# Reordering the start of a chunked attention head: whose products go first on GpSimd

### What is the reference?

```python
q = silu(x @ Wq); k = l2_norm(silu(x @ Wk)); v = x @ Wv      # 16 heads of 8
f = sigmoid(x @ Wf1 @ Wf2)                                   # exp of log_sigmoid
a = k * (-sigmoid(x @ Wgamma)) * f
def step(S, inp):                                            # for each of 512 tokens
    S = S * f_t
    sab = a_t @ S
    S = S + k_t * (sab + v_t)
    o_t = q_t @ S
o = layernorm(o * sigmoid(x @ Wog1 @ Wog2)) * norm_w
x = x + o @ Wo
```

### What was edited?

GpSimd makes `products_a` of block 1 ahead of the output steps 2 and 3 of block 0. The rank additions of quarters 2 and 3 go from GpSimd to VectorE. TensorE opens the u banks before the first transposes; its k, q and norm passes of block 1 go behind the a·k passes of block 0; the passes for B come two chunks later in i = 0 and one later in i = 1. ScalarE takes the square root of the norms ahead of that of the variances, and normalises and copies the third and fourth quarter later; VectorE makes k of block 1 and the first four E2 later. Some banks and waits follow from that. Helpers that only wrap moved code are left out here.

```diff
-        turn_bank = [p1[0], p1[1], p2[0], p2[1], po[:, :, :].rearrange("p b t -> p (b t)"), p2[1],
-                     po[:, :, :].rearrange("p b t -> p (b t)"), po[:, :, :].rearrange("p b t -> p (b t)")]
+        flat_po = po[:, :, :].rearrange("p b t -> p (b t)")
+        turn_bank = [p1[0], p1[1], p2[0], p2[1], flat_po, flat_po, p2[1], p2[1]]
...
+        def late(i, part):
+
+            return {(0, "b"): 2, (1, "a"): 1, (1, "b"): 1}.get((i, part), 0)
...
             def q_pass(b):
-                if b == 1:
-                    pe.wait_ge(act1, act1_count(0, "f"))
-                if b >= 2:
+                if b in (1, 2):
+                    pe.wait_ge(act2, act2_count(b - 1, "pa2"))
+                if b > 2:
                     pe.wait_ge(act2, act2_count(b - 2, "og"))
...
             full_weights()
+            open_banks()
             turn(0)
             turn(1)
-            open_banks()
...
-                        if c == 0:
+                        if c == 0 and b != 1:
                             k_pass(b)
-                        if c == 1:
+                        if c == (5 if b == 2 else 1) and b != 1:
                             q_pass(b)
-                        if c == 3:
+                        if c == 3 and b != 1:
                             norm_pass(b, (0,))
                         if c == 4:
-                            norm_pass(b, (1, 2))
-                        if c == 5:
+                            if b == 1:
+                                k_pass(b)
+                                q_pass(b)
+                            norm_pass(b, range(4) if b == 1 else (1, 2))
+                        if c == 5 and b != 1:
                             norm_pass(b, (3,))
...
-                            if i == -1:
-                                turn(4)
-                                turn(5)
-                        if i == 0 and c in (10, 12):
+                        if i == 0 and c in (4, 7):
+                            turn(4 if c == 4 else 5)
+                        if i == 1 and c in (10, 12):
                             turn(6 if c == 10 else 7)
...
-                        if c == 2:
+                        if c == 2 + late(i, "a"):
                             pa13_pass(j)
-                        if c == 3:
+                        if c == 3 + late(i, "a"):
                             pa2_pass(j)
-                        if c == 4:
+                        if c == 4 + late(i, "b"):
                             pb2_pass(j)
-                        if c == 5:
+                        if c == 5 + late(i, "b"):
                             pb0_pass(j)
-                        if c == 6:
+                        if c == 6 + late(i, "b"):
                             pb13_pass(j)
...
-                        if c == 6 and i == -2:
-                            root(2, slice(8, 16))
-                        if c == 6 and i == -1:
-                            root(3, slice(16, 32))
-                        if c == 6:
+                        if c == (8 if b == 1 else 6):
                             wait(act, inv_spread, b)
                             function(ACT.Sqrt, norm[:, :, :].rearrange("p n h -> p (n h)"), p1[0][:, 0:4 * H], b, "norm")
+                        if c == 8 and i < 0:
+                            root(i + 4, slice(8, 16) if i == -2 else slice(16, 32))
...
-                        if c == 12 and i < 0:
-                            normalise(i + 3)
-                            columns(2 * i + 6)
-                            columns(2 * i + 7)
-                        if c == 8 and i == 0:
+                        if c == 12 and i == -2:
+                            normalise(1)
+                            columns(2)
+                            columns(3)
+                        if c == 1 and i == 0:
+                            normalise(2)
+                        if i == 0 and c in (4, 7):
+                            columns(4 if c == 4 else 5)
+                        if c == 7 and i == 1:
                             normalise(3)
-                        if c == 10 and i == 0:
-                            columns(6)
-                        if c == 12 and i == 0:
-                            columns(7)
+                        if i == 1 and c in (10, 12):
+                            columns(6 if c == 10 else 7)
...
                             spread_out(A, p1[1], 0, 2, -1.0).then_inc(act2, 1)
+                            if j == 0:
+                                silu_k(1)
+                                silu_q(1)
...
-            add_rank(2)
-            add_rank(3)
             for i in range(-2, NBK):
                 j, b = i + 1, i + 2
                 if exists(j):
-                    products_a(j, j % 2)
+                    if j != 1:
+                        products_a(j, j % 2)
                     products_b(j, j % 2)
                     start_Y(j, j % 2)
                     solve_Y(j, j % 2)
                     outputs(j, j % 2, (0, 1))
                 if exists(b):
                     gamma_f(b, b % 2)
+                if j == 0:
+                    products_a(1, 1)
                 if exists(j):
                     outputs(j, j % 2, (2, 3))
...
             statistics(2, (1,))
+            add_rank(2)
+            X_WIDE = {4: ((0, 0),), 5: ((0, 1),), 6: ((1, 0),), 7: ((1, 1),), 8: ((2, 0), (2, 1))}
+            X_DENSE = {5: ((0, 0),), 6: ((0, 1),), 7: ((1, 0), (1, 1)), 8: ((2, 0), (2, 1))}
+            E2_FIRST = {0: (), 1: (), 2: (), 3: (), 4: (), 5: (), 6: (0, 1), 7: (2, 3)}
...
-                        if NCH * i + c >= LAG:
-                            form_E2(NCH * i + c - LAG)
+                        for n in E2_FIRST.get(NCH * i + c, (NCH * i + c - LAG,)):
+                            form_E2(n)
...
-                        if c == 13:
+                        if c == 13 and b != 1:
                             make_k(b, b % 2)
+                        if c == 0 and b == 2:
+                            make_k(1, 1)
                         if c == 15:
                             if i == -2:
-                                dve.wait_ge(pool_added, 2)
+                                add_rank(3)
                                 statistics(3, (2, 3))
```

More of the change, by code:

```diff
@@ L941, in attention_core @@
         S = ps("ps_states", [P, SLOTS, HD, NB])
-        rank_step = sem("rank_step")
         rank_added = sem("last_rank_added")
-        pool_added = sem("last_rank_added_by_pool")
         measured = sem("rows_measured")
@@ L1100, in turn @@
                 pe.wait_ge(rows_ready, n // 2 + 1)
[L1101 to L1104, removed]
+                if n == 6:
+                    pe.wait_ge(act2, act2_count(2, "pb13"))
+                if n in (5, 7):
+                    pe.wait_ge(cols_ready, n)
                 for j in range(4):
@@ L1154, in pa13_pass @@
             def pa13_pass(j):
-                pe.wait_ge(cols_ready, 4 if j == 0 else 6)
+                pe.wait_ge(cols_ready, 4 if j < 3 else 8)
                 if j:
@@ L1162, in pa2_pass @@
             def pa2_pass(j):
-                if exists(j + 1):
+                if j == 0:
+                    pe.wait_ge(act1, act1_count(0, "f"))
+                elif j == 1:
+                    pe.wait_ge(act2, act2_count(0, "og"))
+                elif exists(j + 1):
                     pe.wait_ge(act1, act1_count(j + 1, "q"))
@@ L1175, in pb0_pass @@
                 pe.wait_ge(act2, act2_count(j, "pa2"))
+                if j in (0, 1):
+                    pe.wait_ge(act1, act1_count(j + 1, "q"))
                 mm(p1[1][:, :], hs, flat(pb[0][:, :, :])).then_inc(pass2, 1)
@@ L1208, in collect @@
                     if h == 0:
-                        pe.wait_ge(cols_ready, 8)
+                        pe.wait_ge(cols_ready, 6)
                         wait(pe, o_read, i)
@@ L1325, in x_to_bank, with silu_k, silu_q, spread_norms @@
                 nc.scalar.activation(pc[m % 2][:, :, :, :], Xs[:, h, :, :, lo:lo + 2 * C], ACT.Copy).then_inc(x_in, 1)
+            def silu_k(b):
+                wait(act, k_made, b)
+                function(ACT.Silu, flat(kraw[:, :, :]), p1[0][:, :], b, "k")
+                act.wait_ge(act1, act1_count(b, "k"))
+                nc.scalar.activation(flat(k2[:, :, :]), flat(kraw[:, :, :]), ACT.Square).then_inc(k2_ready, 1)
+            def silu_q(b):
+                wait(act, ZO_ready, b - 1)
+                function(ACT.Silu, flat(q[:, b % 2]), p1[1][:, :], b, "q")
+            def spread_norms(b):
+                act.wait_ge(inv_ready, b + 1)
+                if b:
+                    act.wait_ge(pass1, pass1_count(b - 1, "kinv"))
+                src = norm[:, :, :].rearrange("p n (h o) -> p (n h) o", o=1).broadcast_to([P, 4 * H, HD])
+                nc.scalar.activation(inv[:, :, :].rearrange("p n (h k) -> p (n h) k", k=HD), src, ACT.Copy).then_inc(inv_spread, 1)
             def root(n, s):
@@ L1385, in _ @@
```

(46 more changed lines are left out.)

### What did one profiled run look like?

The page is one execution under the profiler, slowest core; times in us unless marked ns, Lnnn a source line. Parts: engine busy times, 40 slices in busy tenths (PEclk is TensorE's granted clock), DMA queues, the critical chain, the costliest instruction groups (busy, mean ns, idle before and its releaser), DMA issues. The chain is left out here.

```text
span 804.3 us, 9139 instructions
## 1 busy us (share of the span) xinstructions
PE 568.4 (71%) x2735; PEld 397.0 (49%) x2735; DVE 461.1 (57%) x1183; ACT 310.9 (39%) x610; POOL 559.2 (70%) x574
## 2 busy tenths in 40 slices
PE   4706999995366678787787877786780069999950
PEld 3603777774234345454444445564670047777740
DVE  6695212113663388888888888999869412121134
ACT  3512232262258474554636453431241022232620
POOL 1777776556179979899998989926306777775562
PEclk9999999998578789999999999999955579999985
DMA  9923444551403122404040413220201135456417
GB/s 309 402 89 116 149 149 148 182 156 35 112 0 72 46 65 54 105 13 118 1 117 8 111 39 80 60 59 0 80 26 42 52 111 167 133 165 190 136 36 212
DMA packets 79120, 83.35 MB, mean 104 GB/s; under 512 B 7540, under 2 KB 67619, under 8 KB 76000
## 3 DMA queue, kind: packets, MB, share of 16 engines
q1 hardware_dynamic: 70880, 66.49, 29.5%
q0 software_dynamic: 8192, 16.29, 5.9%
HBM read 53.90 MB, written 29.36 MB: 104 GB/s over the span
## 5 line engine op out<-in xcount | busy, mean ns | idle before, releaser
L1081 PE MATMUL att_ps_u<-att_Y_S,constants 128*128 128x256 f32 x256 | 91.8, 441 | 64.1 <-DVE att_Y_S L1633 63.1
L1081 PEld LDWEIGHTS att_ps_u<-att_Y_S,constants 128*128 128x128 f32 x256 | 40.0, 195 | 127.0 <-DVE att_Y_S L1633 124.7
L310 POOL DMA_INDIRECT dispatched_rows<-xnT,second_slot x64 | 62.3, 973 | 40.8 <-DVE second_slot L707 21.6
L319 POOL DMA_INDIRECT expert_outputs<-first_y,first_put_rows x64 | 63.7, 995 | 37.2 <-DVE first_y L807 20.0
L310 POOL DMA_INDIRECT dispatched_rows<-xnT,first_slot x64 | 62.4, 974 | 36.3 <-issue 18.9
L319 POOL DMA_INDIRECT expert_outputs<-second_y,second_put_rows x64 | 63.7, 995 | 32.7 <-issue 17.2
L1649 DVE TENSOR_TENSOR att_Y_S<-att_ps_u,att_K_bar 128x256 f32<-128x256 f32 x128 | 54.2, 423 | 43.4 <-PE att_ps_u L1081 41.1
L586 ACT ACTIVATE second_hT<-second_bank 128x512 f32<-128x512 f32 x64 | 38.2, 597 | 98.9 <-PE second_bank L448 98.9
L1081 PE MATMUL att_ps_o<-att_Z_S,constants 128*128 128x256 f32 x256 | 72.8, 383 | 0.0
L586 ACT ACTIVATE first_hT<-first_bank 128x512 f32<-128x512 f32 x64 | 38.2, 597 | 80.4 <-PE first_bank L448 80.4
L1651 DVE TENSOR_REDUCE att_ps_states<-att_Y_S 128x64 f32<-128x320 f32 x128 | 63.4, 495 | 4.4
(11 more groups left out here) (320 smaller groups left out, 1232.3 us busy)
## 6 DMA issues: line engine op xcount, KB each, us to landing
att_X_spread<-spread_columns SPq DMA_DIRECT2D x16, 1024.0 KB, 7.0
first_w<-in_L_ffn_w SPq DMA_DIRECT2D x32, 256.0 KB, 3.5
second_w<-in_L_ffn_w SPq DMA_DIRECT2D x32, 256.0 KB, 3.3
xnT<-expert_outputs SPq DMA_DIRECT2D x12, 512.0 KB, 6.7
dispatched_rows<-first_expert_rows SPq DMA_DIRECT2D x4, 1024.0 KB, 8.7
expert_outputs<-first_expert_rows SPq DMA_DIRECT2D x4, 1024.0 KB, 14.9
first_expert_rows<-dispatched_rows SPq DMA_DIRECT2D x16, 256.0 KB, 3.9
second_expert_rows<-dispatched_rows SPq DMA_DIRECT2D x16, 256.0 KB, 3.9
```

Source lines behind the costliest of these rows:

```text
L310: nc.gpsimd.indirect_dma_start(out=g.xe_dram, out_offset=bass.IndirectOffsetOnAxis(ap=R.slot[:, k, t:t + 1], axis=0), in_=xn[:, t, :], in_ ...
L319: nc.gpsimd.indirect_dma_start(out=g.y_dram, out_offset=bass.IndirectOffsetOnAxis(ap=put[:, n:n + 1], axis=0), in_=y[:, u, j, :], in_offse ...
L1081: return nc.tensor.matmul(out, w, x, start=start, stop=stop, skip_group_check=not (start and stop))
```

### How long did it take before?

| what | value |
|---|---|
| median of 3 runs | 807.34 us (805.05 to 807.63) |
| the profiled execution, its own time | 806.15 us |
| its span | 804.3 us |
| PE busy | 568.4 us (71%) |
| VectorE (DVE) busy | 461.1 us (57%) |
| GpSimd (POOL) busy | 559.2 us (70%) |
| ScalarE (ACT) busy | 310.9 us (39%) |

### What happened to the run time?

Run time stayed within half a per cent, down by 0.28%.

The kernel became a little faster: the median of 22 executions is 804.67 us (801.94 to 807.52) against 806.34 us (804.76 to 810.67) in 22 of the kernel before. The ratio is 0.9972, with a 95% interval of 0.9962 to 0.9981; that is some 2.3 us of 806.3 (the two medians lie 1.7 us apart). The profiled execution took 807.52 us with a span of 805.7 us, so it is the longest of the 22; a second profile of the same kernel follows further down.

A forecast was written before the change was run, and what follows sets the result against it. The attention stage was taken as bound by a serial recurrence across VectorE and TensorE. 4.5 us from the start plus 5 us of the stall made 9.5 us, less 1.5 us: 8 us, 807.3 to 799 us, range 794 to 804 us.

The forecast's parts named there:

- The stall of 7.04 us: Block 0 of the recurrence: block 1's a·k products, ready some 6.9 us earlier, were to save 5 us of it.
- The start, 4.5 us,: Before block 0: GpSimd begins 4 to 5 us earlier, the recurrence's first step as much or more; 4.5 us gained.
- The step that failed: GpSimd's queue can't follow the whole gain, and VectorE gets two more rank additions: 1.5 us taken off.
- The way to slower: GpSimd waits for block 1's later k before block 0's last outputs; outputs, X, block 2's products slip: about 811 us.

The follow-up runs named there:

- second profile: The changed kernel run once more without an edit, for another profile; 804.05 us, ratio 0.9961 to the kernel before.

### Why was the prediction wrong?

The forecast was 799 us, with 794 to 804 as its range, and a gain of 8 us; the gain is about 2.3 us, a ratio of 0.9972 (0.9962 to 0.9981). The direction was right and the size was not: by its middle the gain lies within 0.3%, to which 0.08 of the chances had been given.

**Main cause.** GpSimd's queue sets when block 2 of the recurrence can run, because TensorE needs GpSimd's products for block 2 within block 1, and the change did not shorten that queue. From its first product of block 0 to its first of block 2 GpSimd took 72.5 us before the change, and 72.5 and 77.2 us in two profiles after it, while block 0 of the recurrence became 5.9 and 4.4 us shorter. Before, GpSimd stood 3.83 us for B and X of block 1. X now comes in time, but the passes for B were put two chunks later; on ScalarE their copies thereby came behind the copies of X and behind the gamma sigmoid with its wait of 3.31 us and its table load of 1.28 us. So GpSimd waited 3.47 us for B in one profile and 5.08 us in the other, and block 1 of the recurrence took 41.5 and 41.6 us, against 36.77 us before. With the copies of B put ahead of those on ScalarE, and all else as changed, the wait was gone, GpSimd's stretch was down to 69.3 us, block 1 took 37.73 us and the kernel 799.5 us (ratio 0.9918 to the kernel before, against 0.9961 of the changed kernel on the same chip). With B late but six GpSimd operations of 5.7 us left out, block 1 took 37.72 us and the kernel 798.8 us. So the lost time hangs on GpSimd's queue, and the wait for B is most of it.

**The stall of 7.04 us** in block 0, while TensorE waited for GpSimd's a·k products of block 1, was taken at 5 us. That was about right: it fell to 1.31 us, a new one of 2.71 us, in which TensorE waits for ScalarE's copies of B, came later in block 0, and block 0 as a whole became 4.4 us shorter in one profile and 5.9 us in the other. With those products put back behind block 0's outputs the stall came back as 6.92 us, and the kernel took 810.4 us, 6.8 us more by the ratios.

**The start, 4.5 us,** was to come from taking rank additions off GpSimd and putting the norm root first. GpSimd's first product came 3.9 and 3.7 us earlier (229.78 and 230.01 us, against 233.71 us), a little under the 4 to 5 us of the estimate. The first state update of the recurrence, which was to come forward by as much, moved by 0.7 us in one profile (264.12 to 263.46 us) and by 4.5 us in the other (259.61 us). Between these two executions of one kernel TensorE's granted clock differed, 0.50 against 0.86 from 246 to 258 us; in both, X of block 0 and block 1's norm root stood behind block 0's B on ScalarE. The clock alone does not account for it: the kernel with B early in block 1 also had 0.50 there, and its first update came at 260.76 us. What decides it stays open. An earlier start of GpSimd did not bring its size either: with the u banks opened behind the first transposes again, the clock from 222 to 228 us was 1.00, GpSimd started 1.2 us earlier still, waited 4.72 us for B, and the kernel took 804.6 us.

**The step that failed** is "GpSimd's own queue, about as long per block as the recurrence, can't follow all of it": 1.5 us were taken off for it and for VectorE's two more rank additions. The place was right and the price was not: block 1 alone gave back 4.8 us. I had looked at what GpSimd no longer does, and not at what it waits for: the diff says that B comes later, B is what GpSimd's output steps read, and I took note only of those steps' own readers. Added up on the second profile: the recurrence began 3.3 us earlier and block 0 took 5.9 us less, 9.2 us where 9.5 us had been forecast; block 1 took 4.8 us more, which leaves 4.5 us at the start of block 2. Block 2 took 0.9 us more than before and block 3 1.1 us less, so nothing further was lost there. Of the 4.5 us some 3.0 us reach the end of the span (801.3 against 804.3 us); the rest goes after the start of block 7, and no run here shows why. In the first profile the same sum leaves nothing at the start of block 2 (0.4 + 4.4 - 4.8), and the medians lie between.

**The way to slower**, GpSimd standing for block 1's k, showed as a wait of 1.92 us in one profile and none of note in the other. The mechanism was real, an in-order GpSimd held by something made later than before, but its object was B and not k.

### What carries over to other kernels?

When passes are moved later, look at every queue that carries them, not only the one whose stall is to go, and at what its readers wait for already: here TensorE's long stall went as meant, and ScalarE's copies of the same data slid behind a wait and a table load. When two engines need about the same time per block, a gain on one is only as large as what the other can follow; add up that engine's waits before and after, from one fixed operation to the next block's first. And where one kernel's profiles differ by twice the gain, read waits within a profile and let the repeated times decide.

### What did the runs show of the hardware?

VectorE slowed down beside GpSimd. An addition of one rank's tile to x (`scalar_tensor_tensor`, 128x128, two inputs in SBUF) takes 0.35 us at the median; eight of them took 2.18 us while GpSimd was idle and 6.32 us while it made block 0's products, and the longest single one 1.35 us:

```profile
220.31 2.18 DVE L1679 SCALAR_TENSOR_TENSOR x_tokens<-gated_outputs,rank_weight,x_tokens 128x128 f32<-128x128 f32 x8
...
229.43 6.32 DVE L1679 SCALAR_TENSOR_TENSOR x_tokens<-gated_outputs,rank_weight,x_tokens 128x128 f32<-128x128 f32 x8
```

The Trainium skill (SBUF — State Buffer, section "SBUF: two separate sides") says that VectorE and GpSimd share a pair of ports as an exclusive lock, that a VectorE operation with two inputs in SBUF contends for it with a GpSimd operation that reads SBUF, and that whichever comes second is blocked for the whole instruction of the other. The trace agrees: the longest of these is 1.0 us longer than the median, and GpSimd's operations in that stretch took 0.56 to 1.38 us each. So moving the rank additions to VectorE freed one stretch of it and slowed another.

TensorE's granted clock in the start-up was not the same from one execution of a kernel to the next: 0.50, the lower of its two levels (1.2 GHz), or 0.86 on average from 246 to 258 us. From 222 to 228 us it hung on what ran just before: with the bank-opening products right ahead of block 0's projections it was 0.98 and 1.00 (the kernel before, and the one with the banks opened late), and with them ahead of the transposes, which wait for VectorE, 0.50 to 0.57.
